# The first layernorm's normalising pass on GpSimd, behind its scalars, in an eight-core transformer layer

## What was changed

The pass `norm1` moves from ScalarE's list to GpSimd's. It becomes a `tensor_scalar` with two scalars per partition, (x times `rs1`) plus `nm1`, float32 in and bf16 out. Each `norm1(k - 1)` stands right behind `ln1(k)` in the list. In place of the wait on GpSimd's own semaphore there is a drain. The order of all other steps stays.

```diff
+        def norm1(i):                                   # gpsimd
+            gpsimd.drain()
+            if i >= NX1:
+                gpsimd.wait_ge(s_ag, i - NX1 + 2)
+            gpsimd.tensor_scalar(slot(xn, i, NX1, C), xs_t(i), rs1[:, i + 1:i + 2], nm1[:, i + 1:i + 2],
+                                 ALU.mult, ALU.add).then_inc(s_n1, 1)
...
-        ln1(0); ln1(1); ln1(2); ln1(3); clear_bands(); ln1(4); weights_mul(0); weights_mul(1); ln1(5)
-        ln1(6); weights_mul(2); ln1(7); weights_mul(3); ln1(8); ln1(9); negate_alpha(); ln2(0)
-        weights_mul(4); ln1(10); ln2(1); ln1(11); weights_mul(5); ln1(12); bias_add(0); weights_mul(6)
+        ln1(0); ln1(1); norm1(0); ln1(2); norm1(1); ln1(3); norm1(2); clear_bands(); ln1(4); norm1(3); weights_mul(0); weights_mul(1); ln1(5); norm1(4)
+        ln1(6); norm1(5); weights_mul(2); ln1(7); norm1(6); weights_mul(3); ln1(8); norm1(7); ln1(9); norm1(8); negate_alpha(); ln2(0)
+        weights_mul(4); ln1(10); norm1(9); ln2(1); ln1(11); norm1(10); weights_mul(5); ln1(12); norm1(11); bias_add(0); weights_mul(6)
...
-        def norm1(i):                                   # scalar
-            scalar.wait_ge(s_ln1, i + 2)
-            if i >= NX1:
-                scalar.wait_ge(s_ag, i - NX1 + 2)
-            scalar.activation(slot(xn, i, NX1, C), xs_t(i), ACT.Identity, bias=nm1[:, i + 1:i + 2],
-                              scale=rs1[:, i + 1:i + 2]).then_inc(s_n1, 1)
...
-        evac_band(1, 0); norm1(7); evac_band(1, 1); norm1(8); norm2(0); evac_band(2, 0); exps(5); evac_t1(7)
+        evac_band(1, 0); evac_band(1, 1); norm2(0); evac_band(2, 0); exps(5); evac_t1(7)
...
```

More of the change, by code:

```diff
@@ L325, in negate_alpha @@
             gpsimd.drain()
-        ln1(0); ln1(1); ln1(2); ln1(3); clear_bands(); ln1(4); weights_mul(0); weights_mul(1); ln1(5)
-        ln1(6); weights_mul(2); ln1(7); weights_mul(3); ln1(8); ln1(9); negate_alpha(); ln2(0)
-        weights_mul(4); ln1(10); ln2(1); ln1(11); weights_mul(5); ln1(12); bias_add(0); weights_mul(6)
-        ln2(2); bias_add(1); weights_mul(7); bias_add(2); ln1(13); ln2(3); weights_mul(8); ln1(14)
-        bias_add(3); ln2(4); weights_mul(9); ln2(5); weights_mul(10); bias_add(4); ln1(15); ln2(6)
-        bias_add(5); ln2(7); weights_mul(11); ln1(16); weights_mul(12); bias_add(6); ln2(8); bias_add(7)
+        ln1(0); ln1(1); norm1(0); ln1(2); norm1(1); ln1(3); norm1(2); clear_bands(); ln1(4); norm1(3); weights_mul(0); weights_mul(1); ln1(5); norm1(4)
+        ln1(6); norm1(5); weights_mul(2); ln1(7); norm1(6); weights_mul(3); ln1(8); norm1(7); ln1(9); norm1(8); negate_alpha(); ln2(0)
+        weights_mul(4); ln1(10); norm1(9); ln2(1); ln1(11); norm1(10); weights_mul(5); ln1(12); norm1(11); bias_add(0); weights_mul(6)
+        ln2(2); bias_add(1); weights_mul(7); bias_add(2); ln1(13); norm1(12); ln2(3); weights_mul(8); ln1(14); norm1(13)
+        bias_add(3); ln2(4); weights_mul(9); ln2(5); weights_mul(10); bias_add(4); ln1(15); norm1(14); ln2(6)
+        bias_add(5); ln2(7); weights_mul(11); ln1(16); norm1(15); weights_mul(12); bias_add(6); ln2(8); bias_add(7)
         weights_mul(13); ln2(9); weights_mul(14); bias_add(8); ln2(10); bias_add(9); weights_mul(15)
@@ L527, in sign @@
                               bias=dlt[:, 0:1]).then_inc(s_sg, 1)
[L529 to L532, removed]
-        evac_band(1, 0); norm1(7); evac_band(1, 1); norm1(8); norm2(0); evac_band(2, 0); exps(5); evac_t1(7)
+        cast(1); cast(3); evac_t1(0); cast(5); cast(7); evac_t1(1); exps(0);
+        evac_t1(2); exps(1); abs_sum(1); abs_sum(3); evac_t1(3); abs_sum(5); abs_sum(7); exps(2)
+        norm_halo(); exps(3); sign(0); sign(1); evac_t1(4); sign(2); sign(3)
+        evac_band(0, 0); evac_band(0, 1); evac_t1(5); sign(4); sign(5); exps(4); evac_t1(6)
+        evac_band(1, 0); evac_band(1, 1); norm2(0); evac_band(2, 0); exps(5); evac_t1(7)
         evac_band(2, 1); evac_t1(8); evac_t2(0); sign(6); sign(7); evac_band(3, 0); exps(6); norm2(1)
-        norm1(9); evac_band(3, 1); evac_t2(1); evac_t1(9); evac_band(4, 0); exps(7); norm1(10); norm1(11)
+        evac_band(3, 1); evac_t2(1); evac_t1(9); evac_band(4, 0); exps(7);
         evac_band(4, 1); exps(8); norm2(2); evac_t1(10); evac_band(5, 0); evac_t1(11); evac_t2(2)
-        evac_band(5, 1); norm1(12); exps(9); norm2(3); evac_band(6, 0); norm1(13); evac_band(6, 1)
+        evac_band(5, 1); exps(9); norm2(3); evac_band(6, 0); evac_band(6, 1)
         evac_t1(12); evac_band(7, 0); evac_t2(3); exps(10); evac_band(7, 1); norm2(4); evac_band(8, 0)
-        evac_t1(13); evac_t2(4); norm2(5); evac_band(8, 1); exps(11); exps(12); norm1(14); evac_t2(5)
-        evac_t1(14); norm2(6); evac_band(9, 0); evac_t2(6); evac_band(9, 1); norm2(7); norm1(15)
+        evac_t1(13); evac_t2(4); norm2(5); evac_band(8, 1); exps(11); exps(12); evac_t2(5)
+        evac_t1(14); norm2(6); evac_band(9, 0); evac_t2(6); evac_band(9, 1); norm2(7);
         evac_band(10, 0); exps(13); evac_t1(15); exps(14); evac_t2(7); evac_band(10, 1); norm2(8)
```

## The computation

```python
def layernorm(x):                       # no weight, no bias
    return (x - mean(x)) / sqrt(var(x) + 1e-5)

def attn(x, w_lin):                     # dynamic convolution, 16 heads, 31 taps
    w = softmax(einsum('btc,fc->btf', x, w_lin).reshape(B, T, 16, 31), axis=-1)
    # out[t, head] = sum over taps k of w[t, head, k] * x[t + k - 30, head]
    ...

def ffn(x, weight, alpha, bias):        # weight quantised to -1, 0, 1
    delta = 0.7 * mean(abs(weight))
    w = where(weight > delta, 1, where(weight < -delta, -1, 0)) * alpha
    return einsum('bsd,od->bso', x, w) + bias

x = x + attn(layernorm(x), w_lin)       # x: (4, 4096, 1024) float32
x = x + ffn(layernorm(x), weight, alpha, bias)
```

## Baseline

| | before |
|---|---|
| median of 3 runs | 181.99 us (181.63 to 197.18) |
| profiled execution, span of the slowest core | 181.4 us (all cores 178.1 to 181.4) |
| TensorE (PE) busy | 138.2 us, 76% |
| VectorE (DVE) busy | 136.5 us, 75% |
| ScalarE (ACT) busy | 124.6 us, 69% |
| GpSimd (POOL) busy | 107.5 us, 59% |
| chain that ended last | PE 59%, DMA 18%, ACT 5%, issue 5%, DVE 4% |
| PE waited for `norm1` (L467) | 18.2 us in 5 waits, 13.5 of them before its first work |

### One profiled run, no edit

One profiled execution on the slowest core, in us unless ns is written; L12 is line 12 of the kernel. 1 busy time (PEld: TensorE's weight loads), 2 busy tenths in 40 slices (PEclk: granted clock), 3 DMA queues, 4 the chain that ended last, 5 costly groups with the idle time before them and its releaser, 6 DMA issues.

```text
span 181.4 us, 4501 instructions; the slowest of 8 cores (178.1 to 181.4 us)
## 1 busy us (share of the span) xinstructions
PE 138.2 (76%) x1394; PEld 82.8 (46%) x1410; DVE 136.5 (75%) x229; ACT 124.6 (69%) x134; POOL 107.5 (59%) x159
## 2 busy tenths in 40 slices
PE   0007595424775778499999999999999999999990
PEld 0003242121443563365756755566666666555540
DVE  0616479899987999918999795996997983976431
ACT  0074639969697997886698898687887768585220
POOL 5221372226771346855989449594999899859610
PEclk9999999965769999759999999999999999999999
DMA  5999999859689959827251659646383836412442
GB/s 140 207 317 329 339 329 345 304 131 228 192 199 219 274 158 210 216 52 210 64 127 53 210 144 254 219 105 259 107 238 104 226 152 193 186 61 108 172 179 117
DMA packets 14506, 34.81 MB, mean 192 GB/s; under 512 B 2610, under 2 KB 5170, under 8 KB 13970
## 3 DMA queue, kind: packets, MB, share of 16 engines
q1 hardware_dynamic: 14482, 34.52, 64.9%
HBM read 19.46 MB, written 10.98 MB: 168 GB/s over the span
## 4 chain that ended last, share of the span: by engine, by line
PE 59%; DMA 18%; issue 5%; ACT 5%; DVE 4%; SPq 4%; POOLq 2%; POOL 0%; DVEq 0%; ACTq 0%
PE ps_ff L620 29%; DMA xs<-x 18%; PE ps_wp L569 12%; PE ps_bt L581 8%; PE ps_pa L597 5%; PE ps_t L607 4%; PE ps_t L557 2%; ACT xn L467 2%; SPq L188 1%; SPq L192 1%; SPq L185 1%; ACT wtern L526 1%; ACT xnT L474 1%; POOLq L295 1%; DVE st L353 1%
## 5 line engine op out<-in xcount | busy, mean ns | idle before, releaser
L620 PE MATMUL ps_ff<-wtern,xn2T 128*128 128x512 bf16 x240 | 56.5, 379 | 1.5 <-issue 0.6
L569 PE MATMUL ps_wp<-wlb,xnT 128*128 128x496 bf16 x128 | 37.1, 442 | 10.6 <-ACT xnT L474 8.4
L489 ACT COPY bts<-ps_bt 128x1024 bf16<-128x1024 bf16 x32 | 32.3, 1010 | 11.3 <-PE ps_bt L581 11.3
L316 POOL TENSOR_TENSOR xs<-xs,biasb 128x1024 f32<-128x1024 f32 x16 | 37.9, 2372 | 2.2 <-ACT xn L495 2.2
L620 PEld LDWEIGHTS ps_ff<-wtern,xn2T 128*128 128x128 bf16 x256 | 24.0, 98 | 25.4 <-issue 0.9
L403 DVE TENSOR_TENSOR xs<-ps_ff,xs 128x512 f32<-128x512 f32 x32 | 21.7, 679 | 15.9 <-PE ps_ff L620 15.6
L306 POOL TENSOR_TENSOR wn<-ex,recs 128x496 bf16<-128x496 f32 x16 | 20.7, 1292 | 17.0 <-DVE recs L398 12.2
L569 PEld LDWEIGHTS ps_wp<-wlb,xnT 128*128 128x128 bf16 x128 | 13.2, 110 | 27.6 <-issue 20.2
L557 PE MATMUL ps_t<-ident,xn 128*128 128x128 bf16 x128 | 11.8, 246 | 18.3 <-ACT xn L467 18.2
L581 PE MATMUL ps_bt<-ident,bn 128*128 128x128 bf16 x256 | 22.5, 233 | 3.6 <-ACT bts L489 3.6
L581 PEld LDWEIGHTS ps_bt<-ident,bn 128*128 128x128 bf16 x256 | 20.3, 150 | 7.5 <-issue 5.1
(11 more groups left out here) (46 smaller groups left out, 196.8 us busy)
## 6 DMA issues: line engine op xcount, KB each, us to landing
xs<-x SPq DMA_DIRECT2D x16, 512.0 KB, 6.0
out<-xs SPq DMA_DIRECT2D x16, 512.0 KB, 3.6
xs<-wt SPq DMA_DIRECT2D x4, 1024.0 KB, 20.0
bn<-stage SPq DMA_DIRECT2D x64, 64.0 KB, 2.8
xhs<-xn SPq DMA_DIRECT2D x31, 128.0 KB, 3.7
wlf<-wl SPq DMA_DIRECT2D x4, 496.0 KB, 10.7
stage<-wn SPq DMA_DIRECT2D x16, 124.0 KB, 2.3
stage<-zero SPq DMA_DIRECT2D x1, 544.0 KB
```

The lines of the kernel that those rows point to most:

```text
L316: gpsimd.tensor_tensor(xs_t(i), xs_t(i), biasb[:], ALU.add).then_inc(s_ba, 1)
L489: scalar.copy(bts[:, o:o + 1024], ps_bt[:]).then_inc(s_ge, 1)
L569: mm = tensor.matmul(ps_wp[:, 0:F], xnT[:, o + cc * 128:o + (cc + 1) * 128], wlb[:, cc * F:(cc + 1) * F], start=(cc == 0), stop=(cc == NC8 ...
L620: mm = tensor.matmul(ps_ff[hf][:], xn2T[:, o + cc * 128:o + (cc + 1) * 128], wtern[:, cc * C + 512 * hf:cc * C + 512 * hf + 512], start=(c ...
```

## Forecast, written ahead of the run

Until about 90 us TensorE waits for its feeders, later TensorE itself is the limit. A gain of 1 to 2 us less 0.5 us for queueing, 0 elsewhere, gave about 1 us: 181.0 us, range 178.0 to 184.3.

## Timing with the edit

Run time went up by 1.3%.

| | before | after |
|---|---|---|
| median | 182.36 us | 184.12 us |
| ratio, 95% interval | | 1.0132 [1.0076, 1.0187] |
| profiled execution, slowest core | 181.4 us | 182.6 us |
| TensorE busy | 138.2 us | 139.6 us |
| VectorE busy | 136.5 us | 135.6 us |

What follows compares the result with a forecast made beforehand.

Steps and rivals of the forecast that it cites:

- The price of a pass on GpSimd: One normalising pass on GpSimd, one tile read and two scalars: estimated 1.2 us, equal to ScalarE, between 0.9 and 2.37 us.
- GpSimd has room: GpSimd, busy 11.23 us in 45 to 68 us and 17.19 in 113 to 136, can take the moved passes.
- What ScalarE's relief is worth, 1 to 2 us: In 45 to 80 us ScalarE loses six passes; earlier signs, band copies and tenth tile's pass gain 1 to 2 us.
- 0.5 us for scalars and softmax weights that queue behind a pass: On GpSimd, scalars and softmax weights now wait behind a moved pass: 0.5 us taken off the gain.
- Nothing changes after 90 us, since TensorE is full there: After 90 us the matmul work is unchanged and TensorE sets the pace: 0 us.
- The strongest way to the other side: A GpSimd pass takes 2.4 us, some five early tiles reach TensorE 1.2 us later, others queue: about 187 us; slower 0.14.

## Looking back

### Why the prediction was wrong

The kernel took 184.12 us, 1.3% more than before (ratio 1.0132 [1.0076, 1.0187]), where 1 us less was forecast (181.0 us). The time lies just inside the stated range of 178.0 to 184.3 us, but the kernel moved the other way.

- **The price of a pass on GpSimd: right.** The estimate was 1.2 us, from a memset of 0.9 us and a two-input addition of 2.37 us as bounds. 14 of the 16 passes took 1.19 us each, with 0.19 us of idle time ahead of them at the drain. The other two took 3.21 and 2.22 us beside VectorE's ternary operations.
- **GpSimd has room: right on the average and misleading.** It was busy 11.23 of 23 us in 45 to 68 us before. After, it was busy 16.61 of 23 us there and 20.54 of 23 us in 68 to 91 us. An engine that works through one list has room only where its next step happens to wait; what stood behind a pass came later by the length of the pass.
- **What ScalarE's relief is worth, 1 to 2 us: not shown.** It was to come from six passes fewer in 45 to 80 us, earlier band copies and an earlier tenth pass. Only four passes started on ScalarE in that stretch. The copies for the band of tile 2 came 1.5 us later, not earlier (63.4 us against 61.9). The tenth pass did start 5.2 us earlier (69.32 us against 74.49), but TensorE's transposes of that tile began at 76.28 us instead of 76.12, right behind those for `norm2` of tile 1 (75.83 us), which stand ahead of them in its list. With all passes on GpSimd and both delays below taken away by order alone, the kernel took 180.40 us, a ratio of 0.9898 [0.9851, 0.9945] to the kernel before, 1.9 us less. That is the forecast size, but what the same orders do without the passes was not tried, so it may be luck.
- **0.5 us for scalars and softmax weights that queue behind a pass: the step that failed.** It is the term that decided, and it was too small by far. Even beside the relief at its low end of 1 us, the measured 2.4 us more than before need some 3.4 us of such delay, an estimate. From the kernel after (1.0132) to the same passes in mended orders (0.9898) lie 2.3%, about 4 us, of which the orders may have given a part by themselves. The term was named without a look at how much time those steps had to spare. They had none: in the kernel before, the second layernorm's pass `norm2` of tiles 0 and 3 began only 0.1 and 0.15 us after its scalars were done (medians over the cores).
- **Nothing changes after 90 us, since TensorE is full there: failed with it.** TensorE was busy all of 91 to 100 us before and 7.5 of 9 us after. A full engine has no slack to absorb a late input; the average told nothing of how late its inputs may be.

The main cause is a chain of two lists. On GpSimd the scalars of the second layernorm stand behind passes of the first. On ScalarE a band copy stands behind the operation that waits for these scalars, though it needs nothing of them; it takes the transposed softmax weights of a later tile from TensorE's output. And TensorE waits for the copy. It acts at two places.

Near 97 us it is shown by a swap of two steps. There `norm2` of tile 3 waited 3.59 us for its scalars and TensorE 1.07 us for the copy behind it (slowest core). With that copy put ahead of `norm2`, every pass left on GpSimd and `norm2` just as late, the kernel took 182.66 us against 184.38 on the same chip, 1.0054 times the kernel before, and TensorE's hole was filled (9.0 of 9 us busy). The same swap took about 1 us and at least 1.5 us off two other kernels that differ only in the order of steps, each pair on one chip.

Near 60 us `norm2` of tile 0 came late in the same way, by 1.7 us, and a second delay lies beside this one. The pass of tile 5, stretched to 3.21 us, held back the softmax weights of tile 2 by 2.7 us (medians over the cores). With the first nine passes back on ScalarE both were gone and the loss was 0.5% (1.0047 [1.0015, 1.008]). With the softmax weights of two tiles put ahead of the passes of tiles 5 and 6, and all passes on GpSimd, the loss stayed (1.011 [1.0037, 1.0184]), since `norm2` of tile 0 then waited 4.55 us for its scalars. With the scalars of tile 0 ahead of the pass of tile 8 as well, it was 0.2% (1.0022 [0.9979, 1.0065]). What the scalars alone would have given, with the weights still late, was not tried, so how the early loss divides between the two stays open.

The strongest way to the other side, as the prediction put it, was a pass of 2.4 us on GpSimd, 187 us. It named the right queues, weights and second-layernorm scalars behind the passes, but asked for a slow pass; a pass of 1.19 us was enough.

The Trainium skill, GPSIMD Engine Reference, section "Engine selection", calls GpSimd roughly line-rate for one-input elementwise work and about two times slower than VectorE for two inputs. The trace agrees on two inputs: 2.37 us for GpSimd's addition of two 128x1024 float32 tiles, against 1.21 us for VectorE's addition of that size with one tile in PSUM. GpSimd's pass, with one tile read, took 1.19 us; no VectorE pass of that kind is in the traces to set beside it.

### What to carry to other kernels

When work moves to an engine with idle time, look not at its busy share but at what stands behind the new step in its list, and follow each of those to its user: a few normalising passes of 1.2 us left TensorE without input for a microsecond and more because the engine in between held an unrelated, ready copy behind the waiting one. Put the small operations that others wait for ahead of the large pass, and the ready step ahead of the one that waits; here that turned 1.3% slower into 1.0% faster, each against the kernel before, with the same work on the same engines. If mending a delay that the trace shows gives nothing, read the new trace for the next wait at the same place before dropping the theory.

### What the runs showed of the hardware

A `tensor_scalar` with two scalars per partition, 128x1024 float32 to bf16, took 1.19 us on GpSimd, against 1.24 us for the same pass on ScalarE. Beside VectorE's ternary operations of 1.2 us, with two SBUF inputs, it took 2.22 us where one overlapped and 3.21 us where two did, while VectorE's took no longer (1.19 to 1.27 us). In the kernel before, softmax weights that otherwise take 1.24 us took 1.99 us there, and one ternary operation took 2.14 us. So of two engines that meet there now the one and now the other is held up. Small steps were held too: one of GpSimd's that writes a single value per partition, 0.23 us elsewhere, took 1.07 us beside a ternary operation.
